# A post-norm attention and FFN layer on eight cores: head loads in small pieces, K rotated in PSUM, scores in single banks

**Trace summary.** The page is one execution under the profiler, slowest core; times in us unless marked ns, Lnnn a source line. Parts: engine busy times, 40 slices in busy tenths (PEclk is TensorE's granted clock), DMA queues, the critical chain, the costliest instruction groups (busy, mean ns, idle before and its releaser), DMA issues.

```text
span 283.2 us, 4202 instructions; the slowest of 8 cores (276.2 to 283.2 us)
## 1 busy us (share of the span) xinstructions
PE 255.2 (90%) x1439; PEld 221.4 (78%) x1439; DVE 190.9 (67%) x289; ACT 189.4 (67%) x295; POOL 167.7 (59%) x96
## 2 busy tenths in 40 slices
PE   7596599999899998999999989999999499997992
PEld 7485588888689887878888878888889378876861
DVE  1565868746985694678579736976894443695963
ACT  3653848588759866895876598687958767632620
POOL 0213736488919664974769098848749399363300
PEclk9999979999999999999999999999999979999998
DMA  6996242824474357436725842676378458557200
GB/s 174 286 308 234 74 120 69 190 108 94 102 220 153 77 115 281 132 94 149 262 56 120 260 159 56 139 289 187 89 228 283 144 160 279 188 193 278 93 2 37
DMA packets 27669, 45.90 MB, mean 162 GB/s; under 512 B 6656, under 2 KB 17792, under 8 KB 27648
## 3 DMA queue, kind: packets, MB, share of 16 engines
q1 hardware_dynamic: 27648, 45.63, 54.3%
HBM read 36.18 MB, written 0.26 MB: 129 GB/s over the span
## 4 chain that ended last, share of the span: by engine, by line
DMA 23%; DVE 20%; issue 17%; ACT 12%; PE 10%; POOL 9%; SPq 7%; DVEq 0%; POOLq 0%; ACTq 0%
DMA raw<-wq_items_in 7%; DVE probs L747 6%; DMA raw<-wv_items_in 6%; SPq L424 5%; DVE S L731 4%; POOL k_rot L470 4%; ACT probs L535 4%; DMA probs<-mask_in 3%; DMA raw<-xt_items_in 3%; ACT probs L528 3%; DMA sink<-wo_items_in 3%; POOL wq_lo L463 2%; POOL wo_lo L463 2%; ACT k_rot L546 1%; DVE O_lo L806 1%
## 5 line engine op out<-in xcount | busy, mean ns | idle before, releaser
L463 POOL TENSOR_TENSOR wq_lo<-raw,wq_hi 128x1024 fp32r<-128x1024 f32 x17 | 41.3, 2442 | 36.0 <-ACT wq_hi L518 26.6
L747 DVE STREAM_TRANSPOSE probs<-probs 128x256 f32<-128x256 f32 (+3 forms) x28 | 37.5, 1349 | 12.2 <-ACT probs L535 12.2
L963 PE MATMUL X<-wv_hi,xT_hi 128*128 128x256 f32 x128 | 36.6, 286 | 1.9 <-DVE V_lo L772 1.9
L470 POOL TENSOR_TENSOR k_rot<-k_rot,sink 128x512 f32<-128x512 f32 x16 | 20.8, 1298 | 26.6 <-ACT k_rot L546 22.6
L965 PE MATMUL X<-wv_hi,xT_lo 128*128 128x256 f32 x128 | 36.2, 283 | 0.0
L964 PE MATMUL X<-wv_lo,xT_hi 128*128 128x256 f32 x128 | 36.2, 283 | 0.0
L528 ACT ACTIVATE probs<-S,neg_max 128x256 f32<-128x256 f32 (+3 forms) x32 | 25.2, 789 | 13.6 <-DVE neg_max L731 13.6
L463 POOL TENSOR_TENSOR wo_lo<-raw,wo_hi 128x1024 fp32r<-128x1024 f32 x14 | 33.4, 2403 | 0.2 <-ACT wo_hi L518 0.2
L963 PE MATMUL X<-xT_hi,wk_hi 128*128 128x512 f32 x64 | 25.3, 396 | 4.9 <-DVE xT_lo L723 3.2
L963 PEld LDWEIGHTS X<-wv_hi,xT_hi 128*128 128x128 f32 x128 | 24.5, 191 | 4.1 <-DVE V_lo L772 3.6
L731 DVE CUSTOM_DVE_ANT_0 S<-S,mask 128x256 f32<-128x256 f32 (+3 forms) x32 | 25.9, 825 | 1.4 <-PE S L965 1.4
(11 more groups left out here) (189 smaller groups left out, 741.9 us busy)
## 6 DMA issues: line engine op xcount, KB each, us to landing
raw<-f_items_in SPq DMA_DIRECT2D x17, 512.0 KB, 5.6
raw<-wq_items_in SPq DMA_DIRECT2D x15, 512.0 KB, 6.2
raw<-wo_items_in SPq DMA_DIRECT2D x15, 512.0 KB, 6.6
PT_lo<-probs SPq DMA_DIRECT2D x28, 128.0 KB, 2.7
PT_lo<-probs SPq DMA_DIRECT2D x28, 96.0 KB, 2.4
raw<-wk_items_in SPq DMA_DIRECT2D x8, 256.0 KB, 2.8
raw<-xt_items_in SPq DMA_DIRECT2D x4, 512.0 KB, 8.9
raw<-wv_items_in SPq DMA_DIRECT2D x4, 512.0 KB, 8.2
```

The source lines that it names most:

```text
L463: nc.gpsimd.tensor_tensor(item_place(item, 1), item_view(item), item_place(item, 0).bitcast(F32), ALU.subtract).then_inc(w_lo_pool, 1)
L470: nc.gpsimd.tensor_tensor(k_rot[:, h], k_rot[:, h], sink[:, h * HALF:(h + 1) * HALF], ALU.mult).then_inc(k_sin_done, 1)
L747: nc.vector.transpose(turned.rearrange("p (b k i) -> p k b i", b=P // Q32, i=Q32), p_cols(g, u).rearrange("p (k i b) -> p k b i", b=P // Q ...
L963: nc.tensor.matmul(acc, ah, bh, start=start, stop=False)
```

**Starting point.**

- time, median of 3 runs: 284.67 us (284.2 to 286.38)
- profiled execution: span of its slowest core: 283.2 us (cores 276.2 to 283.2)
- TensorE busy, matmul / weight load: 255.2 us (90%) / 221.4 us (78%)
- VectorE, ScalarE, GpSimd busy: 190.9 us (67%), 189.4 us (67%), 167.7 us (59%)
- DMA: 45.90 MB, mean 162 GB/s

**Computes.**

```python
x = L0_attn_x                                   # (1, 1024, 512) float32
x = layernorm(x + attn(x, wq, wk, wv, wo))      # 32 heads, 8 KV heads of 128, causal
x = layernorm(x + ffn(x, ln_w, gate_w, up_w, down_w))

def attn(x, wq, wk, wv, wo):
    q, k, v = x @ wq, x @ wk, x @ wv            # q: 32 heads; k, v: 8 heads, each used by 4
    q = q * cos + rotate_half(q) * sin          # k likewise; rotate_half swaps the halves of 128
    att = softmax(where(causal, q @ k.T / sqrt(128), -inf))
    return (att @ v) @ wo                       # wo: (4096, 512)

def ffn(x, ln_w, gate_w, up_w, down_w):         # inner width 1792
    nx = x * rsqrt(mean(x * x) + 1e-5) * ln_w
    return (silu(nx @ gate_w.T) * (nx @ up_w.T)) @ down_w.T
```

**Change tried.**

- xT and the first wv come in 256 KB pieces; raw space is 16 units of 256 KB in a tensor of its own, and an item waits only for the last items in its units. All head items are issued ahead of the rotation tables. In every group but the first, the next weights are issued after the probabilities' transfers, not before.
- K of the first 512 rows and V units 0 and 2 are computed together, chunk by chunk as xT lands; V units 4 and 6 of the first pair follow before the first scores (before, they ran in the first group).
- Keys are ordered for each core so that its own rows stand at every eighth column of xT; the separate copy xO is gone, and Q's stationary operand is a view with a stride of eight.
- K is rotated by VectorE alone: two half-partition products with sin, the product with cos and the sum in place in PSUM; ScalarE's swap copies, GpSimd's sin product and its K_lo are gone. Q's two parts are added on VectorE, so TensorE turns one tensor. All four PT_lo of a group are on GpSimd.
- Scores take one bank where 512 keys or fewer, from four banks in rotation.
- wo of the last group goes to wq's place, its O to wk's; projections are in halves; the input rows are added to Y on TensorE; filler products are fewer (12 at the start, none in the second group or ahead of the last projection). All late FFN weights are split hi on ScalarE and lo on VectorE.

The core of the diff:

```diff
-WARM_UP = 16
+WARM_UP = 12
+HEAD_BANKS = {("k", 0, 0): 0, ("v", 0, 0): 1, ("v", 0, 2): 2, ("k", 0, 1): X_BANKS, ("v", 0, 4): X_BANKS + 1,
+              ("q", 0, 0): 1, ("v", 0, 6): 2, ("qt", 0, 0): 0}
...
-    items = [("wk", 0), ("xt", 0, 0), ("xt", 0, 1), ("wv", 0), ("xo", 0), ("wq", 0, 0), ("wq", 0, 1), ("xt", 1, 0),
-             ("xt", 1, 1), ("wk", 1), ("wq", 1, 0), ("wq", 1, 1)]
+    items = [("wk", 0), ("xt", 0, 0), ("wv", 0, 0), ("xt", 0, 1), ("wv", 0, 1), ("xt", 0, 2), ("xt", 0, 3)]
+    items += [("xt", 1, c) for c in range(NC)] + [("wq", 0, 0), ("wq", 0, 1)]
+    items += [("wk", 1), ("wv", 1), ("wq", 1, 0), ("wq", 1, 1)]
...
             for g in range(GROUPS - 1):
-                free = ITEM_NO[("wq", g + 1, 1)] + RAW_SLOTS + (g % 2 or g == GROUPS - 2)
-                loads(loaded, free)
-                loaded = free
+                ahead = ITEM_NO[("wo", g, 1)] + 1 if g < GROUPS - 2 else ITEM_NO[("wo", g, 1)] + 1
+                if g == 0:
+                    loads(loaded, ITEM_NO[("wk", 2)])
+                    loaded = ITEM_NO[("wk", 2)]
                 for u in tile_order(g):
                     turn_over(g, u)
+                loads(loaded, ahead)
+                loaded = ahead
...
+            def k_rotate(g, h):
+                unit, cols, half = ("k", g, h), slice(h * HALF, (h + 1) * HALF), P // 2
+                acc = bank(unit)
...
+                nc.vector.tensor_tensor(k_rot[0:half, h], acc[half:P], sink[half:P, cols], ALU.mult).then_inc(k_rot_done, 1)
+                nc.vector.tensor_tensor(k_rot[half:P, h], acc[0:half], sink[0:half, cols], ALU.mult).then_inc(k_rot_done, 1)
+                dve.wait_ge(k_rot_done, 2 * (2 * g + h + 1))
+                nc.vector.tensor_tensor(acc, acc, cosk[:, cols], ALU.mult).then_inc(k_cos_done, 1)
+                dve.wait_ge(k_cos_done, 2 * g + h + 1)
+                nc.vector.tensor_tensor(acc, acc, k_rot[:, h], ALU.add).then_inc(k_sum_done, 1)
...
+            def own_rows(c):
+                return [t[:, c * T:(c + 1) * T:CORES] for t in xT]
...
-                    nc.tensor.matmul(acc[:, r * P:(r + 1) * P], q_cos[:, heads], ident[:], start=r == 0, stop=False,
-                                     is_transpose=True)
-                    last = nc.tensor.matmul(acc[:, r * P:(r + 1) * P], q_rot[:, heads], ident[:], start=False,
-                                            stop=r == REP - 1, is_transpose=True)
+                    last = nc.tensor.transpose(acc[:, r * P:(r + 1) * P], q_sum[:, r * HD:(r + 1) * HD], ident[:])
...
             for g in range(GROUPS - 1):
-                va, vb = v_units(g)
-                if g == 1:
-                    pe.wait_ge(exp_done, 3)
-                    keep_clock(6)
                 scores(g, 0)
                 scores(g, 1)
-                if g == 1:
-                    keep_clock(5)
+                scores(g, 2)
                 if g > 0:
                     weighted(g - 1)
-                else:
-                    v_unit(*va)
-                scores(g, 2)
                 scores(g, 3)
                 k_unit(g + 1, 0)
-                if g > 0:
-                    v_unit(*va)
                 k_unit(g + 1, 1)
+                if 0 < g < 5:
+                    project(g - 1, 0)
+                    project(g - 1, 1)
                 q_unit(g + 1)
-                v_unit(*vb)
+                for v in v_units(g)[:-1]:
+                    v_unit(*v)
+                if g >= 5:
+                    project(g - 1, 0)
+                    project(g - 1, 1)
                 q_turn(g + 1)
-                if g > 0:
-                    project(g - 1)
...
+            turn(LAST, 3, 0)
+            turn(LAST, 3, 1)
+            add_rows()
+            project(LAST - 1, 0)
+            turn(LAST, 2, 0)
...
-            keep_clock(6)
-            project(last)
+            project(LAST - 1, 1)
+            project(LAST, 0)
+            project(LAST, 1)
```

More of the change, by code:

```diff
@@ L33 @@
 PAIRS = GROUPS // 2
+LAST = GROUPS - 1
 ITEM = 1024
@@ L87 @@
 UNIT_NO = {unit: n for n, unit in enumerate(UNITS)}
+BANKS = [HEAD_BANKS.get(unit, (n + 2) % X_BANKS) for n, unit in enumerate(UNITS)]
 def x_bank(unit):
-    return UNIT_NO[unit] % X_BANKS
+    return BANKS[UNIT_NO[unit]]
 def filled(unit):
@@ L136, in lo_count, with item_columns, raw_places, raw_unit @@
     return mine.index(item) + 1
[L139 to L155, removed]
+def item_columns(item):
+    return 512 if item[0] in ("wk", "xt") or item[:2] == ("wv", 0) else ITEM
+def raw_places():
+    at, places = 0, []
+    for item in ITEMS:
+        units = item_columns(item) // RAW_UNIT
+        at += at % units
+        places.append(at % RAW_UNITS)
+        at += units
+    return places
+RAW_AT = raw_places()
+def raw_unit(item):
+    return RAW_AT[ITEM_NO[item]]
+def raw_units(item):
+    return range(raw_unit(item), raw_unit(item) + item_columns(item) // RAW_UNIT)
+def last_in_units(item):
+    found = []
+    for unit in raw_units(item):
+        before = [i for i in ITEMS[:ITEM_NO[item]] if unit in raw_units(i)]
+        if before and before[-1] not in found:
+            found.append(before[-1])
+    return found
+def loads_of_unit(item):
+    return sum(raw_unit(i) == raw_unit(item) for i in ITEMS[:ITEM_NO[item] + 1])
 def f_items(kind, j):
@@ L321, in layer_kernel, with v_count, pt_count @@
         down_done, out_ready, out_done = sem("down_done"), sem("out_ready"), sem("out_done")
[L323 to L328, removed]
+        def v_count(unit):
+            return sum(1 for other in UNITS[:UNIT_NO[unit]] if other[0] == "v") + 1
+        def pt_count(unit):
+            return sum(1 for other in UNITS[:UNIT_NO[unit]] if other[0] == "pt") + LAST * UT + 1
         def hi_ready(item):
@@ L643, in _ @@
-            weight_hi(("f", 3))
-            for u in tile_order(last):
-                for part in range(len(pt_parts(u))):
-                    last_pt_hi(last, u, part)
-                if u == UT - 1:
-                    weight_hi(("f", 4))
-                if u == UT - 2:
-                    weight_hi(("wo", last, 0))
-            weight_hi(("wo", last, 1))
+                k_hi(g + 1, 1)
+                if g + 2 < GROUPS:
+                    weight_hi(("wk", g + 2))
+                for v in v_units(g)[:-1]:
+                    v_hi(*v)
@@ new lines, in _ @@
+                pt_hi(g, 3)
+                q_hi(g + 1)
+                v_hi(*v_units(g)[-1])
+                if g + 2 < GROUPS:
+                    weight_hi(("wq", g + 2, 0))
+                    weight_hi(("wq", g + 2, 1))
+                if g % 2 == 1 and g // 2 + 2 < PAIRS:
+                    weight_hi(("wv", g // 2 + 2))
+                for n in F_BEFORE.get(g, ()):
+                    weight_hi(("f", n))
+            exponent(LAST, 3)
+            weight_hi(("wo", LAST - 1, 0))
@@ new lines, in _ @@
+            exponent(LAST, 2)
+            normalise(LAST, 3)
+            normalise(LAST, 2)
+            weight_hi(("wo", LAST - 1, 1))
+            o_hi(LAST - 1)
+            exponent(LAST, 1)
+            exponent(LAST, 0)
+            last_pt_hi(LAST, 3, 0)
+            normalise(LAST, 1)
+            last_pt_hi(LAST, 3, 1)
+            normalise(LAST, 0)
+            for n in F_BEFORE[LAST]:
+                weight_hi(("f", n))
+            last_pt_hi(LAST, 2, 0)
+            last_pt_hi(LAST, 2, 1)
@@ L652, in _ @@
+            last_pt_hi(LAST, 1, 0)
+            last_pt_hi(LAST, 0, 0)
+            weight_hi(("wo", LAST, 0))
+            weight_hi(("wo", LAST, 1))
             weight_hi(("f", 5))
-            o_hi(last)
+            o_hi(LAST)
             weight_hi(("f", 6))
@@ L869, in _ @@
[L869 to L885 removed]
+                k_lo(g + 1, 1)
@@ new lines, in _ @@
+                for v in v_units(g)[:-1]:
+                    v_lo(*v)
+                q_lo(g + 1)
+                v_lo(*v_units(g)[-1])
+            maximum(LAST, 3)
+            maximum(LAST, 2)
+            reciprocal(LAST, 3)
+            reciprocal(LAST, 2)
+            o_lo(LAST - 1)
+            maximum(LAST, 1)
+            maximum(LAST, 0)
+            reciprocal(LAST, 1)
+            reciprocal(LAST, 0)
+            last_pt_lo(LAST, 3, 0)
+            last_pt_lo(LAST, 3, 1)
+            last_pt_lo(LAST, 2, 0)
@@ L1001, in v_unit, with first_units @@
                 acc = open_bank(unit)
-                pe.wait_ge(*lo_ready(("wv", pair)))
+                if pair > 0:
+                    pe.wait_ge(*lo_ready(("wv", pair)))
                 for i in range(2):
                     for c in range(NC):
-                        last = three(acc[:, i * 2 * HD:(i + 1) * 2 * HD], cols(xT, c * T + (t + i) * P, P),
-                                     cols(wv, c * 2 * HD, 2 * HD), c == 0, c == NC - 1)
+                        last = v_tile(acc, t, i, c, c == 0, c == NC - 1)
                 last.then_inc(x_done, 1)
+            def first_units():
+                units = [("k", 0, 0), ("v", 0, 0), ("v", 0, 2)]
```

(56 more changed lines are left out.)

639 lines of the change are left out of this document (278 added, 361 removed).

**Outcome.** Change in run time: +5.8%.

The kernel got slower: 300.78 us, median of 4 runs (300.03 to 302.05), against 284.44 us (median of 4, 282.94 to 286.38) for the kernel before. The ratio is 1.0583, with a 95% interval of 1.0528 to 1.0638.

The account below looks back on a forecast made before the run. The prediction took TensorE to bound the kernel almost everywhere the change acts. Savings of 3.5 + 4.2 + 5.8 + 0.5 + 4.5 less 6 us of new waiting made 12.5 us, so 272 us, range 264 to 282.

Parts of the forecast that it names:

- TensorE bounds the kernel wherever the change acts: Almost everywhere the change acts: TensorE, 90% busy, hardly waits between head and last group, so removed products and waits count.
- 1 us of new waiting for each of six groups: Six groups: weights issued behind probabilities' transfers, ScalarE's splits ahead of exponentials, two more VectorE operations per K half; 6 us lost.
- Half the products of Q's turn: Q's turn in each group: adding first on VectorE leaves four products of about 0.11 us for eight; 3.5 us saved.
- fillers, 4.2 us: Second group and ahead of the last projection: 22 and 12 filler products go, all 4.2 us counted as saved.
- two V units moved forward, 5.8 us: Head: four V units instead of two done before the first scores, so two units, 5.8 us, are saved later.
- First scores near 29 us as before: Head: loads no longer wait for a slot, so first scores stay near 29 us despite two more V units.
- The wait of 2.5 us for K_lo at the first scores goes: First scores: this wait goes, but the first group's scores wait about 2 us on exponentials; 0.5 us in the sum.
- The last group, 4.5 us: Tail: wo split behind fewer weights, half its projection among the turns; 4.2 us wait and part of slow clock go.
- The clock: Tail: part of the slow clock after the 4.2 us wait should go, counted within the 4.5 us saved there.
- The rival, Q's weight loads with a stride: Q's 96 loads: stride of eight doubles their 188 ns, none hides; 18 us cost, 290 us; slower by over 1%: 0.07.

**Why the prediction missed.**

The forecast was 272 us, 12.5 us below the kernel before; measured were 300.8, so 16 us above that kernel. The main cause is the length that VectorE's queue of work in a group has got. K's rotation went from two operations of VectorE for each half (with copies on ScalarE and a product on GpSimd beside them) to four in a row on VectorE, 2.9 us a half. They stand in one queue with the transposition of a 1,024-key tile (2.07 us), K_lo of both halves (one of them was mostly GpSimd's before), Q's rotation and Q's new addition, with hardly a gap between, and TensorE waits at their ends. With only the two half-partition sin products left out of each half, the mean core took 277.1 us where it had taken 295.2 and, before the change, 280.4. The seven regular groups shortened by 18.6 us, and TensorE's waits for K_lo and Q's sum, 19.6 us on one core, fell to 3.5. That the length of this queue makes the loss of the groups is thereby shown; the head (33.6 us against 29.0) and the last group (33.0 against 30.3) stayed longer in that run. Not shown is what its order alone does, nor that an arrangement which keeps the sin part could do as much: the one attempt, which gave copies and product back to ScalarE and GpSimd but in other places than before, took 316.25 us, with waits for both engines inside VectorE's queue and sums that took 1.50 us and not 0.70.

Point by point:

- **TensorE bounds the kernel wherever the change acts, so products removed are time saved.** This is the step that failed. It was true of the kernel before, 90% busy with hardly a wait between head and last group, and the forecast carried it over to a kernel in which VectorE had got more to do. After the change the groups take 27 to 28 us each with or without a V unit (24 products, 2.9 us) in them. The Trainium skill, page "Perfetto Trace Analysis", section "Identifying the Most-Contended Engine", sends the reader to the engine with the highest occupancy first. Here that is TensorE (matmuls 86%, weight loads 76%), and VectorE with 65% sets the groups' period; the measurement decides. Its share is an average over stretches in which it is idle and stretches, like the 12.4 us from the third transposition to Q's sum, in which it is full and others wait.
- **1 us of new waiting for each of six groups, for later loads, ScalarE's order and VectorE's two further operations.** The right item, far too small. In these six groups filler products (2.75 us), two V units (5.8) and half of the transpositions of Q (2.6) went, 11.2 us, and yet they grew by 7.7, so waits, slower clock and longer Q units came to 18.9, some 3 us a group. The size could be estimated from the trace before: two more operations for each half at 0.65 to 0.7 us are 2.8 us a group, Q's addition another 0.7 and the K_lo that came from GpSimd 0.7, less 0.8 because the sum in PSUM takes 0.70 us where the one from SBUF had averaged 1.12; what left VectorE, two PT_lo, had stood behind the chain.
- **Half the products of Q's turn (its transposition on TensorE), 3.5 us; fillers, 4.2 us; two V units moved forward, 5.8 us.** The products did go: Q's turn is four products. The time went into the waits for VectorE. In the last two regular groups, which have the V unit fewer, TensorE waits 3.9 us ahead of Q's turn. Where VectorE was relieved of the sin products, the seven groups took 172.7 us against 180.8 before the change, so there removed products did show.
- **First scores near 29 us as before.** They came at 35.1 us on the mean core. Tables now land at 22.4 us, and only then can VectorE rotate K, up to 28.2; ScalarE, in order, split the second half of wq behind K_hi, at 25.82 us though it had arrived, so TensorE waited 5.22 us for wq_lo and then ran at half clock. With that one split put ahead of K_hi the head was 2.4 us shorter, TensorE's last product came 1.8 us earlier, and the kernel took 300.15 us. With the tables ahead of wq too it took 303.8 us, and the mean core 294.7 us where it had taken 294.6. What the other 3.7 us of the head go back to was not found by a run.
- **The wait of 2.5 us for K_lo at the first scores goes, against 2 us of waiting for exponentials.** The exponentials cost only 0.7 us. The wait for K_lo came back larger: 5.64 us in the first group, 11.5 in all, ahead of products that need K's bank. With the bank released at the cos product these waits went and those for Q's sum grew from 7.9 to 17.2 us on one core; the mean core took 295.1 us, as before that edit.
- **The last group, 4.5 us.** The wait for wo_lo fell from 4.21 to 1.76 us, but the last group took 31.3 us and not 30.3: 3.3 us of waits for PT_lo among the transpositions of the probabilities, and a clock at half speed in part of the stretch from 244 to 252 us (0.69 on average). The FFN won 2.0 us, which the forecast didn't have.
- **The clock.** The forecast counted only a gain from it. After the longer waits it fell instead: the V unit behind the 5.64 us wait took 5.28 us and not 2.88. With filler products in these places it was back at 1.00, and the mean core won 3.6 of its 14.8 lost us. That the granted clock follows how busy TensorE has been lately, at 4/8 or 8/8, is what the Trainium skill says, page "TensorE: Matmul & The Clock Gate", section "What's actually happening"; the trace agrees, with 0.50 from 29.4 to 34 us, behind the 5.22 us wait. So the slow clock mostly follows from VectorE's chain: with two operations out of each half it rose from 0.954 to 0.975 with no filler.
- **The rival, Q's weight loads with a stride, which double and do not hide, 290 us.** They do slow (188 to 330 ns), but they overlap the products: at the full clock a product of Q starts every 0.245 us and not every 0.227, about 1.7 us in eight groups. No run took the stride out by itself.

**What to carry to other kernels.**

When work moves to an engine that isn't the bottleneck, write down that engine's queue for one period, in order, from the first operation that waits for the bottleneck to the last one that the bottleneck waits for; compare this chain's length before and after, and not the shares of the page. Work taken from behind the chain doesn't pay for work put into it. And once a group's length no longer depends on what TensorE has in it, removing products and adding fillers are both beside the point.

**What the runs showed of the hardware.**

- An elementwise product over 64 partitions of 512 float32 takes VectorE 0.69 us, as one over 128 does (0.65 to 0.70), whether it writes SBUF or, in place, PSUM. Swapping the halves with two such products doubles the price.
- The sum of two SBUF tiles of 128x512 took VectorE 0.69 us at best, 1.12 on average in the kernel before and 1.50 with the rotation on three engines, up to 2.9 us; the long ones overlapped an operation of GpSimd. The same sum in place in PSUM took 0.70 us every time.
- A weight load of TensorE whose columns stand at a stride of eight float32 (32 bytes) took 330 ns and not 188. The Trainium skill, page "SBUF — State Buffer", section "Door 1: The DMA port swizzle (why `[64,N]` ≈ `[32,N]`)", tells of cachelines of 16 bytes and a free stride of up to four float32; a load at twice that stride is slower here, as one would expect from it, but no run shows the threshold.
- A V unit without a wait ahead of it took 2.88 us, and one that came behind a wait of 3.90 us and Q's turn took 5.05 us, most of it at half clock (1.2 and not 2.4 GHz). So the wait of 3.90 us cost another 2.2 us behind it, and still fillers returned only a quarter of the mean core's loss, which fits a TensorE that meets VectorE's chain again as soon as it is faster; the fillers also take time of their own.
